# An attention block and a mixture of experts on one core: W2's halves made earlier, and the running key sums reordered

**Trace summary.** The page is one execution under the profiler, slowest core; times in us unless marked ns, Lnnn a source line. Parts: engine busy times, 40 slices in busy tenths (PEclk is TensorE's granted clock), DMA queues, the critical chain, the costliest instruction groups (busy, mean ns, idle before and its releaser), DMA issues.

```text
span 1343.2 us, 20338 instructions
## 1 busy us (share of the span) xinstructions
PE 1329.0 (99%) x8160; PEld 1140.7 (85%) x8160; DVE 820.8 (61%) x1559; ACT 472.3 (35%) x1391; POOL 276.5 (21%) x254
## 2 busy tenths in 40 slices
PE   8999999999999999999999999999999999999998
PEld 6888888888888888888888888888888888878886
DVE  5665666556666665566665566666555656756754
ACT  5333333343333433333324333333333333422221
POOL 3012311131112310231114111221122112212211
PEclk9999999999999999999999999999999999999999
DMA  6000200010000100010001000010000210000010
GB/s 204 17 1 0 56 1 16 1 35 22 16 1 24 32 17 1 18 39 17 1 0 48 9 16 1 25 32 17 1 24 24 64 32 1 2 0 32 16 47 32
DMA packets 35356, 31.73 MB, mean 24 GB/s; under 512 B 7616, under 2 KB 28096, under 8 KB 35264
## 3 DMA queue, kind: packets, MB, share of 16 engines
q1 hardware_dynamic: 35264, 30.44, 7.7%
HBM read 26.24 MB, written 4.19 MB: 23 GB/s over the span
## 4 chain that ended last, share of the span: by engine, by line
PE 96%; DVE 2%; DMA 1%; ACT 0%; issue 0%; POOL 0%; SPq 0%; POOLq 0%
PE p L879 19%; PE p L881 19%; PE p L880 19%; PE t L928 5%; PE s L953 3%; PE o L1069 3%; PE xb L1024 2%; PE o L1005 2%; PE o L1003 2%; PE p L953 2%; PE t L1069 2%; PE xb L978 2%; PE o L1002 2%; PE s L1371 2%; PE s L1372 2%; PE s L1373 2%
## 5 line engine op out<-in xcount | busy, mean ns | idle before, releaser
L879 PE MATMUL p<-wvg_hi,xt_hi 128*128 128x512 f32 x512 | 209.8, 410 | 0.0
L881 PE MATMUL p<-wvg_hi,xt_lo 128*128 128x512 f32 x512 | 200.9, 392 | 0.0
L880 PE MATMUL p<-wvg_lo,xt_hi 128*128 128x512 f32 x512 | 199.9, 390 | 0.0
L526 ACT ACTIVATE v_tok<-p 128x256 f32<-128x256 f32 x128 | 49.8, 389 | 328.8 <-PE p L881 328.8
L691 DVE SCALAR_TENSOR_TENSOR gate<-th,p 128x256 f32<-128x256 f32 x128 | 54.0, 422 | 164.2 <-ACT th L530 160.7
L879 PE MATMUL p<-xt_hi,wsqk_hi 128*128 128x512 f32 x380 | 148.4, 391 | 0.0
L880 PE MATMUL p<-xt_lo,wsqk_hi 128*128 128x512 f32 x380 | 148.2, 390 | 0.0
L881 PE MATMUL p<-xt_hi,wsqk_lo 128*128 128x512 f32 x380 | 147.8, 389 | 0.0
L475 POOL TENSOR_TENSOR orstd<-ovar,minus_half 128x8 f32<-128x8 f32 x32 | 52.5, 1640 | 447.4 <-DVE ovar L824 447.4
L466 POOL TENSOR_TENSOR v_lo<-v_tok,v_hi 128x256 fp32r<-128x256 f32 x96 | 83.6, 883 | 198.7 <-ACT v_hi L535 198.7
L881 PEld LDWEIGHTS p<-wvg_hi,xt_lo 128*128 128x128 f32 x512 | 96.1, 188 | 22.5
(11 more groups left out here) (241 smaller groups left out, 2846.5 us busy)
## 6 DMA issues: line engine op xcount, KB each, us to landing
raw<-in_L_attn_Wv SPq DMA_DIRECT2D x32, 128.0 KB, 2.4
raw<-in_L_attn_Wg SPq DMA_DIRECT2D x32, 128.0 KB, 3.0
raw<-in_L_attn_Wo SPq DMA_DIRECT2D x16, 256.0 KB, 2.8
out<-acc SPq DMA_DIRECT2D x16, 256.0 KB, 2.0
acc<-in_L_attn_hidden_states SPq DMA_DIRECT2D x3, 1024.0 KB, 8.0
raw<-in_L_attn_Ws SPq DMA_DIRECT2D x8, 256.0 KB, 2.8
raw<-in_L_attn_Wq SPq DMA_DIRECT2D x8, 256.0 KB, 2.9
raw<-in_L_attn_Wk SPq DMA_DIRECT2D x8, 256.0 KB, 3.0
```

The lines of the kernel that those rows point to most:

```text
L526: nc.scalar.activation(v_tok[:, c, :], PB[bk][:, 0:VW], ACT.Copy).then_inc(v_done, 1)
L879: nc.tensor.matmul(out_, lh, rh, start=(k == 0), stop=False)
L880: nc.tensor.matmul(out_, lh, rl, start=False, stop=False)
L881: last = nc.tensor.matmul(out_, ll, rh, start=False, stop=(k == n - 1))
```

**Old kernel.**

| what | before |
|---|---|
| median of 3 runs | 1344.43 us (1342.18 to 1344.87) |
| the profiled execution's own time | 1344.9 us |
| its span | 1343.2 us |
| mean granted TensorE clock | 0.997 |
| TensorE matmuls (PE) busy | 1329.0 us (99%) |
| VectorE (DVE) busy | 820.8 us (61%) |
| ScalarE (ACT) busy | 472.3 us (35%) |
| GpSimd (POOL) busy | 276.5 us (21%) |
| share of the chain that ended last | PE 96%, DVE 2%, DMA 1% |

**Task.**

```python
# attention, per head: hk and hv are running sums over the tokens
hk = hk * g_t[:, :, None, :] + k_t[..., None] * p_t[:, :, None, :]      # keys by slot
okT = einsum('bhk,bhkm->bhm', q_t, hk);  pvT = softmax(okT)
hv = hv * g_t[..., None] + p_t[..., None] * v_t[:, :, None, :]          # slots by value
ovT = einsum('bhm,bhmv->bhv', pvT, hv)
o = o * rsqrt(mean(o * o) + EPS) * g_norm * silu(x @ Wg);  x = layernorm(x + o @ Wo)
# experts
h = relu(x @ W1 + b1)
alpha = softmax(h @ W2 + b2)                                            # W2: 512 x 8
out = sum_k alpha_k * U_k (V_k x);  x = layernorm(x + out)
```

**Modification.** W2's raw tile and `w2_pad` move from the experts' memory, which is free only once the attention part is over, to memory of their own. The zeroing moves to the start of the kernel, the load behind that of b1, the high half into the last cell but one behind W1's high half, and the low half into the same cell on VectorE. In every cell the running key sum of chunk 0 moves from between the two first token products to behind the second; that of chunk 1 from behind the second token product to behind the turns; that of chunk 2 from behind the turns to between the slot sums of chunks 1 and 2. VectorE's `keep_keys(1)` moves behind the second gate. `keep_keys(2)` stays ahead of `y_low`.

```diff
@@ -90,6 +90,8 @@
         self.minus_half = sb("minus_half", [P, 2 * CH])
         self.b1_col = sb("b1_col", [P, KT])
         self.b2_row = sb("b2_row", [P, K_EXP])
+        self.w2_pad = sb("w2_pad", [P, KT, P], F32R)
+        self.w2_raw = sb("w2_raw", [P, KT, K_EXP])
         self.st1, self.mv1 = sb("st1", [P, CH, 6]), sb("mv1", [P, CH, 2])
         self.va1, self.rs1 = sb("va1", [P, CH]), sb("rs1", [P, CH])
         self.v_in, self.u_in, self.w1_in, self.small_in = sem("v_in"), sem("u_in"), sem("w1_in"), sem("small_in")
...
@@ -158,6 +162,17 @@
                                      self.w1[0][:, kt, :].bitcast(F32), ALU.subtract).then_inc(self.w1_lo_done, 1)
 
 
+    def w2_high(self, act):
+        act.wait_ge(self.w2_in, 16)
+        act.wait_ge(self.w2_zeroed, 1)
+        self.nc.scalar.activation(self.w2_pad[:, :, 0:K_EXP], self.w2_raw[:], ACT.Copy).then_inc(self.w2_hi_done, 1)
+
+    def w2_low(self, dve):
+        dve.wait_ge(self.w2_hi_done, 1)
+        self.nc.vector.tensor_tensor(self.w2_pad[:, :, K_EXP:2 * K_EXP], self.w2_raw[:],
+                                     self.w2_pad[:, :, 0:K_EXP].bitcast(F32), ALU.subtract).then_inc(self.w2_lo_done, 1)
+
+
     def norm1_stats(self, dve, g):
         for t in range(CH):
             self.nc.vector.bn_stats(out=self.st1[:, t, :], in_=self.tile(g, t)).then_inc(self.stats1, 1)
...
@@ -440,6 +455,7 @@
             for n in range(KT):
                 sp.dma_start(car.b1_col[:, n:n + 1],
                              b1[n * P:(n + 1) * P].rearrange("(p a) -> p a", a=1)).then_inc(car.small_in, 16)
+            sp.dma_start(car.w2_raw[:], W2.rearrange("(a p) n -> p a n", p=P)).then_inc(car.w2_in, 16)
             sp.dma_start(car.b2_row[:], b2.partition_broadcast(P)).then_inc(car.small_in, 16)
 
 
...
@@ -583,6 +599,7 @@
             if cell.b == CELLS - 2:
                 for kt in range(KT):
                     car.w1_high(act, kt)
+                car.w2_high(act)
             values_scalar(act, cell, 2)
             values_high(act, cell, 2)
             act.wait_ge(pz_turned, cell.count(1, 1))
...
@@ -751,8 +768,8 @@
 
             gate_vector(dve, cell, 0)
             keep_keys(0)
+            gate_vector(dve, cell, 1)
             keep_keys(1)
-            gate_vector(dve, cell, 1)
             keep_keys(2)
             if not first(cell):
                 y_low(dve, cell, 0)
...
@@ -796,6 +813,8 @@
 
                     dve.wait_ge(added, CH * (CELLS - B + 1))
                     car.norm1_stats(dve, 0)
+                if c == 2 and cell.b == CELLS - 2:
+                    car.w2_low(dve)
                 if c == 0 and last:
                     car.prep_low(dve, 0, PREP[0])
                     car.prep_low(dve, 1, PREP[1])
...
@@ -829,6 +848,7 @@
             nc.vector.memset(causal[:], 1.0).then_inc(own_done, 1)
             nc.vector.memset(own[:], 0.0).then_inc(own_done, 1)
             nc.vector.memset(e_tok[:], 0.0).then_inc(own_done, 1)
+            nc.vector.memset(car.w2_pad[:].bitcast(F32), 0.0).then_inc(car.w2_zeroed, 1)
             dve.wait_ge(own_done, 4)
             nc.vector.memset(own[0:M, 0, :], 1.0).then_inc(own_done, 1)
             nc.vector.memset(own[M:P, 1, :], 1.0).then_inc(own_done, 1)
...
@@ -979,23 +999,24 @@
                                  start=(c == 0), stop=True, skip_group_check=True).then_inc(hk_summed, 1)
 
             token_proj(pe, cell, 0)
+            token_proj(pe, cell, 1)
             pe.wait_ge(e_tok_done, cell.count(1, 1))
             pe.wait_ge(k_tok_done, cell.count(1, 1))
             running_keys(0)
-            token_proj(pe, cell, 1)
-            running_keys(1)
 
             pe.wait_ge(rz_done, cell.count(1, 1))
             turned(RZ_BANK, [rz_t[:, tokens(c)] for c in range(CH)], rz_turned)
             if not first(cell):
                 turned_y(pe, cell, 0)
-            running_keys(2)
+            running_keys(1)
 
             pe.wait_ge(scores_masked, cell.count(2, 2))
             for c in range(CH):
                 if c == 2 and not first(cell):
                     pe.wait_ge(rz_tok_done, cell.count(1, 1))
                     turned_y(pe, cell, 1)
+                if c == 2:
+                    running_keys(2)
                 o = OB[:, c * P:(c + 1) * P]
                 if c > 0:
                     pe.wait_ge(hk_kept, cell.count(CH - 1, c))
...
@@ -1167,17 +1187,16 @@
         a_top, a_sum = sb("a_top", [P, CH]), sb("a_sum", [P, CH])
         st2, mv2 = sb("st2", [P, CH, 6]), sb("mv2", [P, CH, 2])
         va2, rs2 = sb("va2", [P, CH]), sb("rs2", [P, CH])
-        w2_raw = sb("w2_raw", [P, KT, K_EXP])
         ht_hi, ht_lo = sb("ht_hi", [P, KT, T], F32R), sb("ht_lo", [P, KT, T], F32R)
         lt = sb("lt", [P, T])
 
         AB, XT, WT, PREP = att.hidden_banks, att.turn_banks, att.weight_banks, att.prep_banks
         LB = WT[1]
 
-        w2_in, out_sent, zeroed = sem("w2_in"), sem("out_sent"), sem("zeroed")
+        out_sent = sem("out_sent")
+        w2_pad = car.w2_pad
         stats2, moments2, var2, rstd2, x2_done = sem("stats2"), sem("moments2"), sem("var2"), sem("rstd2"), sem("x2_done")
         h_proj, h_done, logits, vx = sem("h_proj"), sem("h_done"), sem("logits"), sem("vx")
-        w2_hi_done, w2_lo_done = sem("w2_hi_done"), sem("w2_lo_done")
         h_hi_done, h_lo_done = sem("h_hi_done"), sem("h_lo_done")
         logits_t, lt_done, a_joined = sem("logits_t"), sem("lt_done"), sem("a_joined")
         a_biased, a_topped, a_less_top, a_exp = sem("a_biased"), sem("a_topped"), sem("a_less_top"), sem("a_exp")
...
@@ -1189,8 +1208,6 @@
         NORM2 = ([slice(0, CH)], [slice(t, t + 1) for t in range(CH)])
 
         def sync_part(sp):
-            sp.wait_ge(zeroed, 1)
-            sp.dma_start(w2_raw[:], W2.rearrange("(a p) n -> p a n", p=P)).then_inc(w2_in, 16)
             ov = out.rearrange("b (t p) d -> p b t d", p=P)
             for g in range(G):
                 for t in range(CH):
...
@@ -1239,9 +1256,6 @@
                 else:
                     for n in range(KT):
                         hidden(g, n)
-                if g == 0:
-                    act.wait_ge(w2_in, 16)
-                    nc.scalar.activation(w2_pad[:, :, 0:K_EXP], w2_raw[:], ACT.Copy).then_inc(w2_hi_done, 1)
                 act.wait_ge(logits_t, g + 1)
                 nc.scalar.activation(lt[:], LB[:], ACT.Copy).then_inc(lt_done, 1)
                 act.wait_ge(a_less_top, g + 1)
...
@@ -1258,7 +1272,6 @@
                 group(g, g == G - 1)
 
         def vector_part(dve):
-            nc.vector.memset(w2_pad[:].bitcast(F32), 0.0).then_inc(zeroed, 1)
             att.tail_outputs(dve)
             car.prep_low(dve, 4, PREP[4])
             car.prep_low(dve, 5, PREP[5])
...
@@ -1292,11 +1305,6 @@
                     car.norm1_apply(dve, g + 1)
                 if g > 0:
                     norm2(g - 1, 0, NORM2[0][0])
-
-                if g == 0:
-                    dve.wait_ge(w2_hi_done, 1)
-                    nc.vector.tensor_tensor(w2_pad[:, :, K_EXP:2 * K_EXP], w2_raw[:], w2_pad[:, :, 0:K_EXP].bitcast(F32),
-                                            ALU.subtract).then_inc(w2_lo_done, 1)
                 dve.wait_ge(logits, g + 1)
                 by_token = WT[0][:].rearrange("p (t n) -> p t n", t=CH)
                 nc.vector.tensor_tensor(alpha[:], by_token[:, :, 0:K_EXP],
...
@@ -1413,7 +1421,7 @@
 
                 vx_tile(0)
                 if g == 0:
-                    pe.wait_ge(w2_lo_done, 1)
+                    pe.wait_ge(car.w2_lo_done, 1)
                     pe.wait_ge(car.prep_lo, 2 * KT)
                 for n in range(KT):
                     pe.wait_ge(h_lo_done, g * KT + n + 1)
```

More of the change, by code:

```diff
@@ L99, in __init__ @@
         self.rstd1, self.x1_done = sem("rstd1"), sem("x1_done")
+        self.w2_in, self.w2_zeroed = sem("w2_in"), sem("w2_zeroed")
+        self.w2_hi_done, self.w2_lo_done = sem("w2_hi_done"), sem("w2_lo_done")
         self.x_turned, self.x_hi, self.x_lo = sem("x_turned"), sem("x_hi"), sem("x_lo")
@@ L200, in build @@
         car = Carried(nc, whole)
-        att = attention(nc, whole, car, x, Wq, Wk, Wv, Wg, Ws, Wo, g_norm, U, V, W1, b1, b2)
-        ffn = experts(nc, whole, car, att, W2, out)
+        att = attention(nc, whole, car, x, Wq, Wk, Wv, Wg, Ws, Wo, g_norm, U, V, W1, b1, W2, b2)
+        ffn = experts(nc, whole, car, att, out)
         block = whole.enter_context(nc.Block())
@@ L232, with attention @@
     pass
-def attention(nc, whole, car, x, Wq, Wk, Wv, Wg, Ws, Wo, g_norm, U, V, W1, b1, b2):
+def attention(nc, whole, car, x, Wq, Wk, Wv, Wg, Ws, Wo, g_norm, U, V, W1, b1, W2, b2):
     acc, ident, minus_half = car.acc, car.ident, car.minus_half
@@ L1144, in attention, with experts @@
         return stage
-def experts(nc, whole, car, att, W2, out):
+def experts(nc, whole, car, att, out):
     G = B
@@ L1161, in experts @@
         sb("carried", [P, car.later_tiles, KT * D])
-        w2_pad = sb("w2_pad", [P, KT, P], F32R)
```

**Estimate beforehand.** The prediction took TensorE, busy 99% of the span, as the bound: 1344.4 - 5.0 (pause and slow stretch) + 0.6 (cells) = 1340.0 us, 8 times in 10 between 1337.8 and 1343.6.

**Outcome.** Change in run time: -0.49%.

| what | before | after |
|---|---|---|
| median | 1344.74 us (5 runs, 1342.18 to 1345.06) | 1337.73 us (5 runs, 1337.21 to 1337.96) |
| ratio | | 0.9951, 95% interval 0.9936 to 0.9965 |
| span of the profiled execution | 1343.2 us | 1335.7 us |
| mean granted TensorE clock | 0.997 | 0.999 |

What follows compares the result with a forecast made beforehand.

Steps and rivals of the forecast that it cites:

- the removed pause ahead of the first group's logits: First expert group: TensorE's 3.26 us idle, released by W2's low half, would go, saving 3.3 us.
- the slow stretch behind it: Matmuls after the pause, about 0.42 us apart against 0.23, were assumed to speed up with its removal, saving 1.5 + 0.2 us.
- the removed wait's place: At the logits: the other operand's last low half ends at 1192.38, read only by the seventh matmul, so no new wait.
- W2's zeroing and halves: At their new places they were to land where VectorE and ScalarE have room; no separate cost was given.
- The key sums: In every cell: each takes 0.22 us wherever it stands, so moving them saves TensorE nothing.
- tighter handovers: In the cells, VectorE's side tightens but just fits; charged 0.02 us per cell, 0.6 us in all.
- the last state: End of a cell: kept at 608.06, its reader's weights load at 608.13; lateness was the slower case, 7.8 us, giving 1347.2.

**Why the prediction missed one term and got the other right.**

**The main cause of the 7.0 us is the removed pause ahead of the first group's logits, with the slow stretch behind it.** The prediction put the two at 3.3 + 1.7 = 5.0 us, and this step was right. Between the traces of before and after, TensorE gains 3.42 us up to the first logits matmul and 1.66 us more until the clock is back, 5.08 us in all. With W2's move alone the kernel took 1338.64 us against 1343.65 on the same chip, 5.0 us less. When the changed kernel was made to wait at that place for a norm that the logits don't need, the time went back up from 1337.73 to 1342.39 us.

**Nothing took the removed wait's place.** The prediction said that the hidden layer's last low half comes early enough for the seventh logits matmul, which it took for its reader; the seventh waits for it and the eighth reads it, and the conclusion holds either way. After, the half ends at 1189.62, the seventh starts at 1190.81, and TensorE runs on without a gap. The prediction also said that W2's zeroing and halves find room at their new places: the last two cells of the changed kernel, the first of which holds the halves, start 35.99 us apart, like the others.

**The slow stretch belongs to the pause.** The prediction assumed this; the added wait shows it. With W2 made early, 3.2 us of idle time still brought a granted clock of 0.50 behind it, and 1.5 us of loss beside the wait (3.37 us up to the first logits matmul, 4.87 us up to the first product behind the logits). The Trainium skill, "TensorE: Matmul & The Clock Gate", Part 1, says that the clock gate goes by how busy the array has lately been, and names two states, in which it passes half or all of the pulses; the trace agrees with that rule: 0.50 and 1.00 are the levels seen, and the lower one follows the idle stretch. The same section of the Trainium skill gives a start-to-start time of N ÷ 1.2 GHz at the lower level, by which 512 columns take an estimated 0.427 us; the trace of the kernel before has 0.42 to 0.43.

**The key sums were mis-judged, in sign and size.** The prediction reasoned that a key sum costs TensorE 0.22 us wherever it stands, and charged 0.6 us for tighter handovers. Both parts failed. No handover held TensorE up: the last state was kept 0.07 us before its reader's weights loaded, as worked out, and the charge was not owed. And the place did matter: a key sum alone between two token products cost more than one beside other full-precision matmuls (products and turns whose operands are not split). With the sum of chunk 0 alone put back between the products, these two products and the sum took 5.84 us instead of 5.77, the cell 36.04 instead of 35.99 us, and the kernel 1339.21 us (1338.41 to 1339.31) instead of 1337.73 (1337.21 to 1337.96). In time, the reordering was worth 0.9 us (1338.64 with W2's move alone, 1337.73 with both) to 1.0 us (1343.65 before, 1342.65 with the reordering alone). The runs of the first pair do not overlap (1338.38 to 1338.79 against 1337.21 to 1337.96), though they were not taken side by side; those of the second do. The cell of the trace is shorter in both pairs, by 0.035 and 0.060 us.

Over the token products and the key sums alone (starts in the trace, mean of 29 cells), the old order costs 0.049 us with W2 moved and 0.064 us without, and the sum of chunk 0 put back by itself 0.059 us. What TensorE does in the rest of a cell takes the same time in all these kernels to 0.006 us, except for the output product, which differs by up to 0.017 us.

**Why the place matters, as far as it was shown.** The mistake was to read the cost off the sum's own start and the next one's. Behind a full-precision matmul the first split matmul holds 0.31 us, which the short 0.14 us of the sum ahead of it pays for; but the following ones are still a little slow. The mean distances between starts in a cell's first token product, which follows a full-precision matmul (changed kernel), and in the second, which continues the run:

```
behind a full-precision matmul: 0.312 0.231 0.231 0.236 0.228 0.233 0.231 0.227 0.227 0.227 0.227 us
continuing the run:             0.227 0.227 0.227 0.227 0.227 0.227 0.227 0.227 0.227 0.227 0.227 us
```

In the kernel before, the second product had the sum ahead of it and ran 0.314 0.235 0.233 0.236 0.224 0.231 0.236 and so on; the eleven distances behind the first are together 0.047 us above 11 times 0.227. That, with 0.137 + 0.314 - 0.227 = 0.224 us for the sum and the return, makes 0.27 us for the lone sum where 0.22 was reckoned. It also bears on three extra sums, added to every cell of the changed kernel: set apart in one product, with three split matmuls behind each, they cost 0.24 us each instead of the 0.22 that each costs in a row behind the product. The kernel took 2.6 us more with them apart (1360.06 us against 1357.49), and not the 6.5 us more that a fixed 0.07 for each visit would have brought. So the surcharge is no fixed price of 0.07 us for the switch; a part that builds up over the matmuls behind it fits both. What in the hardware makes it was not tested.

**What is left of the 7.0 us.** 5.0 for W2 and 1.0 for the sums make 6.0. The median of the kernel before was 1344.74 us beside the changed kernel and 1343.65 beside these runs, which is the remaining 1.1 us. In the traces, the changed kernel reached its first cell 0.5 us earlier, mostly by waits on x's landing and its low halves; the first cell began at 26.16 us before and at 25.65 after, but with W2's move alone at 25.59 and with the sum of chunk 0 put back at 26.13, so this goes up and down without regard to the change. The cells of the kernel before (36.06 us) and of the one with W2's move alone (36.02 us) have the same order and differ by 0.04 us, 1.2 us over the cells; 0.027 us of it lies in the cell's first and last token products, which follow full-precision matmuls in both (2.850 and 2.852 us against 2.837 and 2.838). Whether that comes from where tiles lie in memory or from the single execution that was traced stays open.

The forecast of 1340.0 us, with a range from 1337.8, was thus 2.3 us too high: 1.6 us by the key sums' term (0.6 charged, 1.0 gained); the rest is no more than the scatter of the kernel before. The measured 1337.73 lies just below the range.

**What to carry to other kernels.**

Where TensorE is busy 99% of the span, look for its few longest pauses and price each together with the matmuls behind it: here 3.3 us of waiting cost 5.0 in the median. A small operand's split that sits behind a long in-order queue (here behind a norm that it has nothing to do with) can be made in a quiet stretch if it gets memory of its own. Put small full-precision matmuls beside others of their kind rather than alone between split products, and price a placement over the whole run of matmuls behind it, not by the next start alone.

**What the runs showed of the hardware that was not expected.**

- The kernels with the pause scatter more than those without. With it: 1341.97 to 1345.53 us (kernel before, 21 runs), 1341.14 to 1343.85 (key sums alone, 11), 1340.74 to 1343.82 (pause put back, 10). Without it: 1337.21 to 1337.96, 1338.38 to 1338.79, 1338.41 to 1339.31 (5 each). Since the pause put back into the changed kernel brings the scatter back as well, it goes with the pause; in the traces, the loss behind it was 1.66 us (kernel before), 1.52 (key sums alone) and 1.5 us (pause put back). The mean granted clock, known for every execution, goes along with the time: with the pause put back, the fastest (1340.74 us) has 1.000, the next seven (1341.92 to 1342.61) 0.997 or 0.998, the two slowest (1343.72 and 1343.82) 0.996. The fastest is 3.0 us above the changed kernel's median, no more than the pause itself; the slowest is 6.1 us above it. So how much slow clock follows the pause differs from execution to execution, and the 5.0 us are the price in the median. The Trainium skill, "TensorE: Matmul & The Clock Gate", Part 1, says of the warm-up that it is "run-variable"; the scatter agrees with that, though only one execution of each kernel was traced.
- The logits' first matmuls (high half of the hidden layer) take 0.398 us in the six traces with W2 at its new place in memory, the one with the pause included, and 0.389 us in the two with W2 at the old one (medians of 16). The move also shifts the hidden layer's tiles, so it may be their address or W2's. Most of the 0.36 us given back in the experts' part arises in these matmuls and the products right behind them. Why an address should count was not tested.

The matmuls on W2, with W2's move alone and then with the key sums alone (duration in ns, least, median and largest; first and last start):

```profile
L1427 PE MATMUL t<-ht_hi,w_pad x16: 394/398/398, 1190.5 to 1308.5; 128*128 128x512 f32 x16
```

```profile
L1421 PE MATMUL t<-ht_hi,w_pad x16: 389/389/796, 1193.6 to 1312.9; 128*128 128x512 f32 x16
```
